# Moving the six value projections of batch 0, the head masks, the bias addition and the exponential's first steps to other places in the instruction streams of a two-layer gated cross-attention and mixture-of-experts kernel

**Profile.** How to read it: one execution, slowest core, us unless ns; L and a number is a source line. 1 busy time by engine, 2 the same in 40 slices (tenths; PEclk the granted TensorE clock), 3 DMA queues, 4 the chain that set the end, 5 groups by cost and what they waited for, 6 DMA issues and landing times.

```text
span 998.0 us, 21996 instructions
## 1 busy us (share of the span) xinstructions
PE 880.1 (88%) x7463; PEld 695.9 (70%) x7463; DVE 667.0 (67%) x1532; ACT 498.5 (50%) x1058; POOL 503.0 (50%) x525
## 2 busy tenths in 40 slices
PE   1879999999888989986878999999999976999994
PEld 1678889988776778665556676776776766666663
DVE  6484667667687677776757777778787776743333
ACT  4353555555442545553336666566666553234441
POOL 2798888998821233421105756465565572124420
PEclk9876999999965999998969999999999998999998
DMA  5514434348537223536302222222222248911114
GB/s 185 157 45 110 126 92 106 98 105 222 178 110 239 73 83 108 149 103 211 123 28 65 65 86 76 74 85 85 63 85 64 84 135 270 336 41 58 59 44 127
DMA packets 81485, 113.73 MB, mean 114 GB/s; under 512 B 7786, under 2 KB 60083, under 8 KB 81284
## 3 DMA queue, kind: packets, MB, share of 16 engines
q1 hardware_dynamic: 75556, 99.92, 33.5%
q0 software_dynamic: 4032, 11.02, 3.7%
q10 hardware_dynamic: 1824, 1.84, 0.5%
HBM read 75.78 MB, written 36.96 MB: 113 GB/s over the span
## 4 chain that ended last, share of the span: by engine, by line
PE 43%; POOL 22%; DVE 12%; issue 10%; ACT 6%; DMA 5%; SPq 1%; ACTq 0%; POOLq 0%; DVEq 0%
POOL Z L1293 8%; POOL qz L1370 5%; POOL Z L1301 5%; PE pb L849 4%; PE tp L905 4%; PE sp L2051 4%; PE tp L2051 4%; PE pb L2081 3%; POOL Z L1298 3%; PE sp L891 3%; PE pb L870 3%; PE tp L2276 2%; ACT ST L1038 2%; PE pb L926 2%; PE sp L1907 2%
## 5 line engine op out<-in xcount | busy, mean ns | idle before, releaser
L1045 ACT ACTIVATE ST<-tp 125x672 f32<-125x672 f32 (+1 forms) x128 | 93.6, 731 | 165.1 <-PE tp L905 165.1
L1293 POOL TENSOR_SCALAR Z<-Z 128x512 f32<-128x512 f32 x94 | 141.4, 1505 | 24.8 <-DMA Z<-in_moe 20.0
L891 PE MATMUL sp<-KT,qz 128*112 128x375 f16 (+1 forms) x768 | 123.5, 341 | 32.9 <-ACT ST L1038 16.5
L905 PEld LDWEIGHTS tp<-identf,ST 112*125 112x125 f32 x768 | 102.0, 196 | 24.5 <-issue 14.2
L905 PE MATMUL tp<-identf,ST 112*125 112x112 f32 x768 | 114.8, 288 | 4.3 <-POOL ST L1400 3.3
L891 PEld LDWEIGHTS sp<-KT,qz 128*112 128x112 f16 (+1 forms) x768 | 69.1, 132 | 66.1 <-ACT ST L1038 24.8
L1301 POOL TENSOR_TENSOR Z<-Z 128x512 f16<-128x512 f32 x94 | 108.9, 1158 | 6.2
L1855 POOL DMA_INDIRECT back<-ST,slot_row x42 | 44.3, 1055 | 127.2 <-ACT ST L1965 66.6
L1174 DVE TENSOR_SCALAR_CACHE_REDUCE ST<-sp 112x375 f32<-112x375 f32 x128 | 65.0, 546 | 43.0 <-PE sp L891 43.0
L1849 POOL DMA_INDIRECT ST<-rows,slot_from x42 | 42.1, 1001 | 95.3 <-DVE slot_weight L1834 61.2
L922 PEld LDWEIGHTS pb<-V,ST 125*112 125x112 f32 x768 | 86.6, 189 | 0.2 <-ACT ST L1045 0.2
(11 more groups left out here) (360 smaller groups left out, 2025.3 us busy)
## 6 DMA issues: line engine op xcount, KB each, us to landing
Z<-in_moe SPq DMA_DIRECT2D x86, 256.0 KB, 3.2
cut_scratch<-Z SPq DMA_DIRECT2D x86, 256.0 KB, 2.5
KT<-cut_scratch SPq DMA_DIRECT2D x16, 384.0 KB, 8.0
W<-cut_scratch SPq DMA_DIRECT2D x8, 512.0 KB, 5.2
W<-cut_scratch SPq DMA_DIRECT2D x32, 128.0 KB
W<-w_scratch SPq DMA_DIRECT2D x6, 512.0 KB, 7.4
V<-cut_scratch SPq DMA_DIRECT2D x8, 384.0 KB
own_scratch<-Z SPq DMA_DIRECT2D x8, 256.0 KB, 2.7
```

Source lines behind the costliest of these rows:

```text
L891: mm = pe.matmul(SB_[j][0:S, 0:L.keys], q, kT[bs % 2][qb][r, t, 0:L.keys], start=(n == 0), stop=(n == 2))
L905: mm = pe.transpose(TB_[j][0:CHUNK, c * S:(c + 1) * S], P_[:, st % 2, j, c * CHUNK:(c + 1) * CHUNK], identf[0:S, 0:S])
L1045: act.activation(PT[:, st % 2, :, 0, :] if l else PT0[:, st % 2, :, :], TP2[0:CHUNK, :, 0:NCH * S], ACT.Copy)\
L1293: pool.tensor_scalar(whole, whole, WS, None, ALU.mult).then_inc(s["cut_up"], 1)
```

**Timings so far.**

| | us |
|---|---|
| median of 3 runs (lowest to highest) | 996.41 (993.91 to 1000.79) |
| the profiled execution: its own time / its span | 999.74 / 998.0 |
| busy PE / VectorE (DVE) / ScalarE (ACT) / POOL | 880.1 / 667.0 / 498.5 / 503.0 |
| chain that ended last: PE / POOL / DVE / issue | 43% / 22% / 12% / 10% |

**Computes.**

```python
x = x + tanh(g_xattn[0]) * L0_attention(layernorm(x), ctx)       # 16 heads of 16, 112 queries, 375 keys, 8 batches
x = x + tanh(g_ffn[0])   * L0_ffn(layernorm(x))                  # below
x = x + tanh(g_xattn[1]) * L1_attention(layernorm(x), ctx)       # 16 heads of 64, low-rank additions, 4 own tokens
x = x + tanh(g_ffn[1])   * L1_ffn(layernorm(x))                  # shared expert and top 2 of 8, SiLU
# L0_ffn(x):
xn = layernorm(x) * gamma + beta
abel = gelu(xn @ abel_w + abel_b)
moe = sum over the top 2 of 8 experts of softmax weight * (gelu(xn @ ew1 + eb1) @ ew2 + eb2)
for i in range(3): moe = moe @ expm(gens[i])                     # 256 x 256 matrix exponentials
gate = sigmoid(concat([abel, moe]) @ gc_w + gc_b)
out = x + abel * (1 - gate) + moe * gate
```

**Change tried.** The six value units of batch 0 leave the mixing and run in the second attention's opening, behind its two query units and ahead of the own tokens' unit; the load of their weights goes last. In the second attention the second query unit, the key units and the `i` unit of the next batch each go one step later. In the first attention the masks of batch b + 1 are built after two pieces of batch b instead of at the start of batch b + 1, the addition of the output bias goes ahead of the first masks (with its own early load), and the sync queue issues each fetch before the store. In the routing stage the ranks' and the table's products go earlier in TensorE's stream, the exponential's preparation on VectorE goes behind the routing, and the two Horner units ahead of the tiles go beside them (eight tiles instead of six have two units beside them).

```diff
-HEAD = 2
-DOUBLE = 6
+HEAD = 0
+DOUBLE = 8
...
         else:                                   # Layer, index 1: step of each unit of the next batch
-            at = dict(enumerate((0, 1, 2, 3, 4, 5, 6, 7, 8, 9, 10, 12, 13, 13, 14, 15, 15)))
+            at = dict(enumerate((0, 2, 3, 4, 5, 6, 7, 8, 9, 10, 11, 12, 13, 13, 14, 15, 15)))
...
         def merged_sync(sp, parts, done):
-            if parts[0] == 2:
+            if parts[0] == 1:
...
         def prologue_units(L):
-            ahead = L.v_units + L.k_units if L.index else []
+            ahead = L.k_units if L.index else []
+            rest = L.q_units + L.v_units + L.i_units if L.index else L.front
             found, done = [], 0
-            for n, u in enumerate(ahead + [u for u in L.front if u not in ahead]):
+            for n, u in enumerate(ahead + rest):
...
             for _, kind, u, n, ns, _ in prologue_units(L):          # attention_tensor
+                if l and u == L.v_units[0]:
+                    pe.wait_ge(s["routed_in"][0], 16 * len(HOMES0) * E + 32)
                 unit(kind, u, n, ns, 0, 0)
...
             for n in range(FIRST_LAYER):                            # pieces_sync
-                piece_store(sp, n)
                 if n + 2 < FIRST_LAYER:
                     piece_fetch(sp, n + 2)
+                piece_store(sp, n)
...
+                out_bias_gpsimd(pool, 0)                            # attention_gpsimd, layer 0
+                masks(0, 0)
                 for b in range(B):
-                    masks(b, b)
-                    if b == 1:
-                        out_bias_gpsimd(pool, 0)
                     for n in range(pieces_by(b), pieces_by(b + 1)):
+                        if b + 1 < B and n == pieces_by(b) + 2:
+                            masks(b + 1, b + 1)
                         for part in range(3):
                             piece_gpsimd(pool, n, part)
...
-        ahead_units = L1.v_units + L1.k_units
+        ahead_units = L1.k_units
...
             for b in range(B):                                      # abel_tensor
-                if b == 2:
+                if b == 1:
                     ranks_tensor(pe, 0)
-                if b == B - 1:
+                if b == 5:
                     table_tensor(pe, 0)
...
                 mm.then_inc(s["f_mm_0"], 1)                         # mix_tensor
-                if 1 <= b <= FIRST_V:
-                    ahead_tensor(pe, b - 1)
...
                     gate(b - 1)                                     # mix_vector
-                if 2 <= b:
-                    ahead_vector(dve, b - 2)
...
             chunks_sync(sp, 2, NE)                                  # sync: before the first wait now
+            for l in range(2):
+                o = ROW[f"bo{l}"][0]
+                sp.dma_start(out_bias[:, l, :], a["rows"][0, o:o + C].partition_broadcast(S)).then_inc(s["w1_in"], 16)
...
-            merged_sync(sp, (2,), s["routed_in"][0])
             own_sync(sp)
             merged_sync(sp, (1,), s["e_in"])
             merged_sync(sp, (0, 3), s["w1_in"])
+            merged_sync(sp, (2,), s["routed_in"][0])
...
             earlier_vector(dve)                                     # vector
-            expm_first_vector(dve)
             route_vector(dve, 0)
             table_vector(dve, 0, 0, TABLE)
-            eyes_vector(dve)
             table_end_vector(dve, 0)
             owner_vector(dve, 0)
             bias_vector(dve)
-            expm_vector(dve, range(HEAD))
+            expm_first_vector(dve)
+            expm_rest_vector(dve)
+            eyes_vector(dve)
             tiles0_vector(dve)
...
             bias_tensor(pe)                                         # tensor
-            expm_tensor(pe, range(HEAD))
             tiles0_tensor(pe)
```

More of the change, by code:

```diff
@@ L434, in landing @@
             if n >= F0:
-                return s["chunk_in"][(n - F0) % STAGES], 16 * (4, 4, 10)[(n - F0) % STAGES] + 16 * ((n - F0) // STAGES + 1)
+                return s["chunk_in"][(n - F0) % STAGES], 16 * (4, 4, 8)[(n - F0) % STAGES] + 16 * ((n - F0) // STAGES + 1)
             return s["chunk_in"][group0[n][0]], 16 * group0[n][1]
@@ L784, in front_done @@
             if isinstance(bs, int) and bs == 0:
-                ahead = len(L.v_units) + len(L.k_units)
-                return last if L.index == 0 else {"v": len(L.v_units), "q": ahead + len(L.q_units),
-                                                  "k": ahead + len(L.q_units), "i": len(L.front)}[which]
+                ahead = len(L.k_units)
+                return last if L.index == 0 else {"q": ahead + len(L.q_units), "k": ahead + len(L.q_units),
+                                                  "v": ahead + len(L.q_units) + len(L.v_units), "i": len(L.front)}[which]
             if bs == 1 and isinstance(bv, int):
@@ L1247, in attention_vector @@
             if l == 0:
-                dve.wait_ge(s["chunk_in"][2], 16 * 10)
+                dve.wait_ge(s["chunk_in"][2], 16 * 8)
                 dve.tensor_scalar(lora_s[:, :], lora_s[:, :], 1.0 / (RANK * WS * WS), None, ALU.mult)\
@@ L1349, in out_bias_gpsimd @@
             if l == 0:
-                pool.wait_ge(s["chunk_in"][2], 16 * 10)
+                pool.wait_ge(s["w1_in"], 16 * 2)
                 pool.wait_ge(s["tanh_done"], 1)
@@ L1472, in build @@
         L1 = layers[1]
-        FIRST_V, FIRST_K = len(L1.v_units), len(L1.v_units) + len(L1.k_units)
-        ahead_units = L1.v_units + L1.k_units
+        FIRST_K = len(L1.k_units)
+        ahead_units = L1.k_units
         ahead_stage = flat[:, 0:1024].rearrange("p (a n) -> p a n", a=2)
@@ L1491, in ahead_tensor @@
             if n == 0:
-                pe.wait_ge(s["routed_in"][0], 16 * len(HOMES0) * E + 32)
                 pe.wait_ge(s["below_set"], 2)
-            if n == FIRST_V:
                 pe.wait_ge(s["e_in"], 32 + 32)
@@ L2287, in expm_first_scalar, with expm_second_scalar @@
                            scale=WS / 2 ** SQ).then_inc(s["e_hi"], 1)
+        def expm_second_scalar(act):
             for g in range(3):
@@ L2318, in expm_parts_vector, with expm_rest_vector @@
                                      ALU.mult, ALU.subtract).then_inc(s["e_lo"], 1)
+        def expm_rest_vector(dve):
             for g in range(3):
@@ L2449, in _ @@
                 sp.dma_start(router_bias[:, l, :], a["rows"][0, o:o + E].partition_broadcast(S)).then_inc(s["chunk_in"][2], 16)
-            for l in range(2):
-                o = ROW[f"bo{l}"][0]
-                sp.dma_start(out_bias[:, l, :], a["rows"][0, o:o + C].partition_broadcast(S)).then_inc(s["chunk_in"][2], 16)
             sp.wait_ge(s["zero_set"], 1)
@@ L2538, in _ @@
             abel_scalar(act)
-            for n in range(HEAD):
-                expm_scalar(act, [n])
+            expm_second_scalar(act)
             tiles0_scalar(act)
@@ L2543, in _ @@
             turn_scalar(act, 2)
-            for n in range(FIRST_V):
-                ahead_scalar(act, n)
             mix_scalar(act)
             ipa_scalar(act)
-            for n in range(FIRST_V, FIRST_V + 3):
+            for n in range(3):
                 ahead_scalar(act, n)
             norm_scalar(act, 3)
-            for n in range(FIRST_V + 3, FIRST_K):
+            for n in range(3, FIRST_K):
                 ahead_scalar(act, n)
@@ L2593, in _ @@
             dve.wait_ge(s["ffn"], FFN0)
-            norm_vector(dve, 3, X, Y, (FIRST_V, FIRST_V + 3))
+            norm_vector(dve, 3, X, Y, (0, 3))
             ipa_vector(dve)
-            for n in range(FIRST_V + 3, FIRST_K):
+            for n in range(3, FIRST_K):
                 ahead_vector(dve, n)
@@ L2629, in _ @@
             ipa_tensor(pe)
-            for n in range(FIRST_V, FIRST_K):
+            for n in range(FIRST_K):
                 ahead_tensor(pe, n)
@@ L2633, in _ @@
             pe.wait_ge(s["ln_tlo"], TURN0[4])
-            pe.wait_ge(s["w1_in"], 16 * 4)
+            pe.wait_ge(s["w1_in"], 16 * 6)
             pe.wait_ge(s["ipa_lo"], 3)
```

**Outcome.** The kernel after takes 985.35 us (median of 11 runs, 983.44 to 991.48); the kernel before, run beside it, 1000.73 us (11 runs, 993.91 to 1005.7). A gain of over 1% had been given a chance of 0.30, a change within 1% the 0.62. The profiled execution after took 985.29 us and has a span of 983.5 us, beside 999.74 and 998.0 before.

A forecast was written before the change was run, and what follows sets the result against it. Bound taken as TensorE in both attentions and the tiles, and a serial VectorE chain in routing, mixing and layer norm. Sum: 996.4 - 4 + 1 - 1 - 1, about 991 us, range 981 to 1000.

The forecast's parts named there:

- The second attention: Second attention: one query unit and the keys a step later spread the first head pair's work, about -1 us over eight batches.
- The first attention: First attention: fetches issued first and earlier masks free POOL from its waits, about -4 us for the kernel.
- The step that failed: First attention: kernel gains only TensorE's 6.3 us wait for masks, less the first batch's, since TensorE is over 90% busy.
- The waits for fetched pieces: First attention: POOL waited 18.7 us for fetched pieces; freeing it gains the kernel only what TensorE waited.
- Routing and tiles: Routing: exponential's preparation leaves the path ahead of the ranks, -2 us; tiles: two Horner units in a full stage, +3; net +1.
- the 1.9 us of cuts: Routing: VectorE cuts for the exponential's preparation, counted with 1.1 us of scaling as leaving the path ahead of the ranks.
- The mixing and the opening: Mixing: six value units removed, -7 us; second attention's opening: they return, partly in a 2.56 us wait, about +6; net -1.
- The failed step: Second attention: later query and key units spread the work; TensorE has little idle time to give, so about -1 us.
- The way to the other side: Emptier mixing lowers the clock, opening and tiles overrun their gaps: about 1001 us; slower by over 1% was given 0.08.

**Why the prediction was right, and where its sum was wrong.**

The number came out inside the range, but by luck in part. The sum started from 996.4 us, the median of three executions, where eleven gave 1000.7; it missed 15.8 us of gain in the first attention and 7.6 us of loss in the second, and these two partly cancelled. The outcome lies 4.4 us above the lower end of a range 19 us wide, in the class that had been given 0.30.

The main cause of the measured 15.4 us is the first attention, 19.8 us shorter in the traces, and in it the order of the sync queue, which now issues the fetch of the next weight piece ahead of the store of the last. With each store issued ahead of the fetch again, and nothing else, the kernel took 1004.2 us instead of 985.4 (0.5% more than the kernel before beside it, instead of 1.3% less). The same order put into the kernel before, beside a later bias addition, took it from 997.9 to 976.7 us. The place of the bias addition is a second part, whose size is open: put back alone it left the kernel at 991.7 us, 6.3 more, but with overlapping intervals, and moved out of the way in the kernel before, alone, it left 997.9 us of 1000.6, no difference. The second attention, 6.6 us longer, gave part of the gain back. The two parts alone, fetches first and the addition later, made the kernel before 22.1 us faster (976.7 us beside 998.8), at least as much as the whole change.

- **The first attention was priced at -4 us, and gave -19.8.** The step that failed is that the kernel gains only what TensorE had waited for POOL's masks, since TensorE is busy in over 90% of nearly every slice. From 64 to 94 us most of that busy time was at half clock: 10.0 of 10 us busy from 70 to 80 at a granted clock of 0.50, with 52 products where the kernel after has 91. The row of the clock under the row of busy time said so on the page before. And what TensorE waits for POOL is small only as long as TensorE itself is late. With the long stretch at half clock gone and POOL's queue as long as before, its waits for masks went from 6.3 to 12.2 us. POOL's last piece and the attention's end kept in step: 278.2 and 290.7 us before, 260.1 and 272.5 us after.
- **A meeting of two engines was overlooked**: POOL's 4.52 us addition of the bias, read as work of POOL alone. VectorE's cut beside it took 5.20 us, against 1.70 with the addition elsewhere. The Trainium skill, in SBUF — State Buffer, section "SBUF: two separate sides", says that GpSimd and a VectorE operation with two operands in SBUF exclude each other for a whole instruction when the GpSimd operation reads SBUF too. Here the trace agrees: the cut ended 1.57 us after the addition, and POOL's next multiplication, begun within the cut, took 2.97 us instead of 1.49. Not every row does: in the kernel after, the same cut began 0.7 us before the recorded end of a POOL multiplication and still took 1.70 us. What the meeting costs the kernel is less plain. The clock fell to 0.50 at 64 us, 3 us before the wait of 2.72 us that the cut caused, so the meeting can explain at most why it stayed low for 30 us. With the addition put back into the kernel after, the clock did fall within the wait of 3.13 us behind the cut, and was 0.51 for 16 us.
- **The waits for fetched pieces were read as free for the kernel.** They were 23.4 us, nearly all the idle time that POOL had from its first mask to the last piece at 278.2 us, so they set when that piece was done. In the kernel before with the addition later, fetches first brought it from 278.6 to 256.4 us. With stores first in the changed kernel it came at 286.7 us instead of 260.1, and VectorE stood 15.2 us for it. A fetch issued ahead of the store landed in 3.2 us instead of 4.0, and the waits fell to 3.2 us. The Trainium skill, in DMA: Bandwidth & Descriptors, section "Two DMAs through the same engine are not ordered", states that descriptors of one queue start in order on an engine; a fetch that no longer stands behind 256 KB of a store fits that.
- **Routing and tiles were right** (-2 and +3 forecast, -2.8 and +2.5 measured): the exponential's preparation left the routing and came back as a wait of 5.17 us ahead of the first tile (1.62 before), and the two Horner units went into a full stage. One reading was off: the 1.9 us of cuts, counted as ahead of the ranks, began at 304.32 us, behind the ranks' products at 302.36 and ahead of the table's. No kernel with this part alone was run.
- **The mixing and the opening were right** (-7 and +6 forecast, -6.4 and +5.6 measured). The value projections moved, and their cost moved with them. With them alone put back the two stages together took 46.6 us instead of 46.1.
- **The second attention was forecast at -1 us and came out at +6.6.** The failed step is that a later second query unit and later key units would spread the work at no cost: each steady batch took 40.6 us instead of 39.5. With the old steps alone back the kernel took 981.6 us and its batches 39.5 us. ScalarE's wait for the own tokens' scores grew by 1.0 us in a batch; that this alone is the cost was not separated.
- **The way to the other side**, a clock that falls after an emptier mixing, did not come: the clock was 0.78 from 480 to 500 us, at the opening, and in the kernel before 0.67 from 500 to 520 us, at the same place.

What stays open: the clock between 50 and 95 us differs among kernels with the same instructions there. With the first attention as in the kernel after and no long cut, the stretch from the first scores to the first residual update was 56.4, 58.9 and 60.1 us in three traces, and 68.1 us in the one with stores first, whose clock was 0.50 from 70 to 80 us. With one trace of each kernel, how many of the 15.4 us that this stretch gave belong to the meeting and how many to chance is not settled; the 6.3 us of the times with the addition put back are not clear of noise either. The clock's part in the whole gain can be estimated: among 19 executions of the kernel before, a mean granted clock lower by 0.01 went with a time longer by about 5.5 us, and the mean was 0.928 in these and 0.947 in the 11 of the kernel after, which gives about 10 of the 15.4 us; it is an estimate, and says nothing of what moved the clock. Fetches first without the addition moved were not tried in the kernel before, nor the early masks alone.

**What to carry to other kernels.**

Read busy time together with the clock: an engine that is 100% busy at half clock has more to give than its idle time says. Look, too, for one operation that takes three times its usual duration beside a GpSimd operation, but check in rows of 1 us whether the clock fell after it or before. Where two engines are both full, price them both: taking one limit away shows nothing until the other goes too. In a queue that serves a double buffer, issue the transfer that an engine waits for next ahead of the one that is needed only later.

**What the runs showed of the hardware that was not expected.**

- An operation that another engine holds up is shown as long, not as idle: 5.20 us for a cut of 1.70 us, with no wait in its row.
- Two issues of 256 KB swapped in one queue changed the fetch's landing from 4.0 to 3.2 us and the store's from 2.8 to 3.5 us, and the same swap put back alone made a kernel of 985.4 us 18.8 us longer.
- TensorE's granted clock fell from 0.98 (63 to 64 us) to 0.50 (64 to 65 us) in the kernel before with no wait longer than 1.12 us in the 10 us ahead of it, and then stayed at 0.50 to 94 us, with TensorE 100% busy from 70 us on. In the kernel with stores first it stood at 0.50 from 70 to 80 us with one wait of 1.4 us between 55 and 82 us.
